# Attention scores of two heads from 64 partitions each, without zero padding of q

### What is the reference?

```python
B, N, DIM = (4, 8192, 1024); H, DH, W = (16, 64, 128)
def attn(x, wq, wkv, wo, bo):                       # x: (32, 2048, 1024), f32
    q = x @ wq
    k, v = jnp.split(x @ wkv, 2, axis=-1)
    qw, kw, vw = map(to_windows, (q, k, v))         # (b*h, n // w, w, dh)
    kw, vw = (add_prev_window(kw), add_prev_window(vw))
    sim = jnp.einsum('bwid,bwjd->bwij', qw, kw) * dh ** -0.5
    sim = jnp.where(causal, neg, sim)               # 128 x 256 for a window
    out = jnp.einsum('bwij,bwjd->bwid', softmax(sim), vw)
    return merge_heads(out) @ wo + bo
def ffn(x, w_gate, w_up, w_down):
    h = silu(fp4_linear(x, w_gate)) * fp4_linear(x, w_up)
    return fp4_linear(h, w_down)                    # inner width 2816
x = x + attn(layernorm(x), ...)
x = x + ffn(layernorm(x), ...)
```

### What was edited?

The two copies of q become one of 128 partitions, which leaves the two heads in their own halves, and the zeroed buffer goes. A score matmul reads 64 partitions alone: 0 to 63 for the first head, 64 to 127 for the second. The two heads of a pair now write to different PSUM banks (a bank holds one head's two windows, where it held one window's two heads), and the mask is added for each head once both windows' scores are issued. `weighted` finds its tiles in the new order.

```diff
-    for off, size in ((A_QZ, 2048), (A_ZK, 128), (A_VZ, 1040)):
+    for off, size in ((A_ZK, 128), (A_VZ, 1040)):
...
     def evac_q(n, bank, col, tok):
-        for j in range(2):
-            t_qe[n] = act.step(lambda e, j=j: e.activation(
-                out=c.b(A_QZ + (n % 2) * 1024 + j * 512, [[1, 512]], j * 64, 64),
-                in_=c.p(col, [[1, 512]], j * 64, 64), func=AF.Copy, scale=0.125),
-                [t_const, t_sim.get((n - 2, 1)), tok])
-        bank_free[bank] = t_qe[n]
+        t_qe[n] = bank_free[bank] = act.step(lambda e: e.activation(
+            out=c.b(A_QZ + (n % 2) * 512, [[1, 512]]), in_=c.p(col, [[1, 512]]),
+            func=AF.Copy, scale=0.125), [t_sim.get((n - 2, 1)), tok])
...
     def scores(n, hf):
...
             for wi in range(2):
                 w = 2 * hf + wi
-                col = PS_S + (2 * hf + wi) * 512
                 here = (cc % 2) * 512 + w * 128
                 for j in range(2):
-                    lhs = c.b(qb + j * 512 + w * 128, [[1, 128]])
-                    out = col + j * 256
+                    def half(off, dims, j=j):
+                        return c.b(off, dims, j * 64, 64)
+                    lhs = half(qb + w * 128, [[1, 128]])
+                    out = PS_S + (2 * hf + j) * 512 + wi * 256
...
                     else:
-                        e.matmul(c.p(out, [[1, 256]]), lhs, c.b(kb + here - 128, [[1, 256]]),
-                                 start=(j == 0), stop=False)
-                ins = e.matmul(c.p(col + order(n, w)[1], [[256, 2], [1, 128]]), c.mask[:],
+                        e.matmul(c.p(out, [[1, 256]]), lhs, half(kb + here - 128, [[1, 256]]),
+                                 start=(wi == 0), stop=False)
+            at = [order(n, 2 * hf + wi)[1] for wi in range(2)]
+            for j in range(2):
+                col = PS_S + (2 * hf + j) * 512
+                ins = e.matmul(c.p(col + at[0], [[256 + at[1] - at[0], 2], [1, 128]]), c.mask[:],
                                bass.AP(c.ident, 0, [[W, 128], [0, 2], [1, 128]]),
                                start=False, stop=True)
...
-                    pt = A_PT + s * 1024 + i * 256
+                    pt = A_PT + s * 1024 + (j * 2 + wi) * 256
```

More of the change, by code:

```diff
@@ L31 @@
 A_QZ = A_XNT + 2 * 4096
-A_KR = A_QZ + 2 * 1024
+A_KR = A_QZ + 2 * 512
 A_VR = A_KR + 8 * 1024
@@ L524, in scores @@
         kb = A_KR + p * 1024
-        qb = A_QZ + (n % 2) * 1024
+        qb = A_QZ + (n % 2) * 512
         def fn(e):
@@ L529, in fn @@
                 w = 2 * hf + wi
-                col = PS_S + (2 * hf + wi) * 512
                 here = (cc % 2) * 512 + w * 128
                 for j in range(2):
-                    lhs = c.b(qb + j * 512 + w * 128, [[1, 128]])
-                    out = col + j * 256
+                    def half(off, dims, j=j):
+                        return c.b(off, dims, j * 64, 64)
+                    lhs = half(qb + w * 128, [[1, 128]])
+                    out = PS_S + (2 * hf + j) * 512 + wi * 256
                     if w == 0 and cc % CPS == 0:
-                        e.matmul(c.p(out, [[1, 128]]), lhs, c.b(A_ZK, [[1, 128]]),
-                                 start=(j == 0), stop=False)
-                        e.matmul(c.p(out + 128, [[1, 128]]), lhs, c.b(kb + here, [[1, 128]]),
+                        e.matmul(c.p(out, [[1, 128]]), lhs, half(A_ZK, [[1, 128]]),
+                                 start=True, stop=False)
+                        e.matmul(c.p(out + 128, [[1, 128]]), lhs, half(kb + here, [[1, 128]]),
                                  start=False, stop=False)
                     elif here == 0:
-                        e.matmul(c.p(out, [[1, 256]]), lhs, c.b(kb, [[896, 2], [1, 128]]),
-                                 start=(j == 0), stop=False)
-                    else:
-                        e.matmul(c.p(out, [[1, 256]]), lhs, c.b(kb + here - 128, [[1, 256]]),
-                                 start=(j == 0), stop=False)
-                ins = e.matmul(c.p(col + order(n, w)[1], [[256, 2], [1, 128]]), c.mask[:],
+                        e.matmul(c.p(out, [[1, 256]]), lhs, half(kb, [[896, 2], [1, 128]]),
+                                 start=(wi == 0), stop=False)
+                    else:
+                        e.matmul(c.p(out, [[1, 256]]), lhs, half(kb + here - 128, [[1, 256]]),
+                                 start=(wi == 0), stop=False)
+            at = [order(n, 2 * hf + wi)[1] for wi in range(2)]
+            for j in range(2):
+                col = PS_S + (2 * hf + j) * 512
+                ins = e.matmul(c.p(col + at[0], [[256 + at[1] - at[0], 2], [1, 128]]), c.mask[:],
                                bass.AP(c.ident, 0, [[W, 128], [0, 2], [1, 128]]),
```

### What did one profiled run look like?

The page is one execution under the profiler, slowest core; times in us unless marked ns, Lnnn a source line. Parts: engine busy times, 40 slices in busy tenths (PEclk is TensorE's granted clock), DMA queues, the critical chain, the costliest instruction groups (busy, mean ns, idle before and its releaser), DMA issues.

```text
span 3359.1 us, 53513 instructions; the slowest of 8 cores (3324.0 to 3359.1 us)
## 1 busy us (share of the span) xinstructions
PE 3012.8 (90%) x16736; PEld 1498.0 (45%) x16736; DVE 2787.1 (83%) x4993; ACT 1620.6 (48%) x3146; POOL 1189.5 (35%) x1912
## 2 busy tenths in 40 slices
PE   2788988888898898518999999999999999999997
PEld 1444444444444454204444444444444444444443
DVE  1888887888887889319999999999999999999994
ACT  3767766666676675214333333343343344334431
POOL 2123222222222322204444444444444444444431
PEclk7899999999999999759999999999999999999999
DMA  9689889888998897666333333333333333333332
GB/s 169 150 183 203 202 192 184 189 191 193 195 193 203 190 200 169 155 134 137 92 92 92 92 92 87 92 92 87 89 92 92 92 92 92 84 92 88 91 80 70
DMA packets 818805, 445.58 MB, mean 133 GB/s; under 512 B 736352, under 2 KB 747616, under 8 KB 818528
## 3 DMA queue, kind: packets, MB, share of 16 engines
q1 hardware_dynamic: 782112, 348.83, 48.8%
q0 software_dynamic: 36416, 93.34, 9.1%
HBM read 186.19 MB, written 84.41 MB: 81 GB/s over the span
## 4 chain that ended last, share of the span: by engine, by line
PE 67%; DVE 10%; DMA 7%; SPq 6%; issue 4%; ACT 4%; POOL 2%; POOLq 0%; ACTq 0%; DVEq 0%
PE ps L911 35%; PE ps L925 18%; PE ps L440 11%; DMA bfar<-bfar 6%; DVE far L555 2%; ACT bfar L563 2%; DVE far L259 1%; SPq L619 1%; SPq L571 1%; ACT bfar L458 1%; DVE far L498 1%; SPq L856 1%; SPq L858 1%; PE ps L544 1%; DVE far L246 1%
## 5 line engine op out<-in xcount | busy, mean ns | idle before, releaser
L911 PE MATMUL ps<-bfar 128*128 128x512 bf16 x6144 | 1264.7, 363 | 96.8 <-DMA bfar<-bfar 91.6
L440 PE MATMUL ps<-bfar 128*128 128x512 bf16 x4096 | 1001.4, 389 | 154.6 <-ACT bfar L458 100.1
L911 PEld LDWEIGHTS ps<-bfar 128*128 128x128 bf16 x6144 | 602.4, 98 | 731.9 <-issue 107.5
L1034 POOL TENSOR_TENSOR bfar<-bfar,far 128x512 bf16<-128x512 bf16 (+1 forms) x512 | 503.2, 1002 | 957.6 <-DVE far L1017 953.8
L925 PE MATMUL ps<-bfar 128*128 128x512 bf16 x2816 | 651.4, 380 | 5.9 <-DVE far L1049 5.9
L440 PEld LDWEIGHTS ps<-bfar 128*128 128x128 bf16 x4096 | 385.8, 100 | 566.7 <-issue 213.3
L949 ACT ACTIVATE far<-ps 128x512 f32<-128x512 f32 (+1 forms) x384 | 214.7, 559 | 852.6 <-PE ps L911 840.2
L563 ACT ACTIVATE bfar<-ps,far 128x256 bf16<-128x256 f32 x1024 | 422.5, 474 | 299.4 <-DVE far L555 295.6
L925 PEld LDWEIGHTS ps<-bfar 128*128 128x128 bf16 x2816 | 276.0, 98 | 327.5 <-issue 10.6
L966 ACT ACTIVATE far<-far 128x512 f32<-128x512 f32 (+1 forms) x512 | 289.8, 599 | 265.0 <-DVE far L1017 265.0
L990 DVE TENSOR_REDUCE far<-far 128x32 f32<-128x512 f32 (+1 forms) x512 | 308.7, 644 | 70.7 <-ACT far L956 70.6
(11 more groups left out here) (68 smaller groups left out, 2753.2 us busy)
## 6 DMA issues: line engine op xcount, KB each, us to landing
far<-x SPq DMA_DIRECT2D x128, 512.0 KB, 5.2
far<-x1s SPq DMA_DIRECT2D x128, 512.0 KB, 3.8
x1s<-far POOLq DMA_DIRECT2D x64, 512.0 KB, 4.0
out<-far POOLq DMA_DIRECT2D x64, 512.0 KB, 3.0
far<-wgate SPq DMA_DIRECT2D x44, 256.0 KB, 4.0
far<-wup SPq DMA_DIRECT2D x44, 256.0 KB, 4.0
bfar<-bfar SPq DMA_TRANSPOSE x700, 3.8
far<-wdown SPq DMA_DIRECT2D x40, 256.0 KB, 3.6
```

The costliest lines, as they stand in the source:

```text
L440: ins = e.matmul(c.p(col, [[1, 512]]), lhs(k), rhs(k), start=(k == 0), stop=(k == 7))
L911: ins = e.matmul(c.p(col, [[1, nw]]), c.b(xo + k * 128, [[1, 128]]), c.b(woff + k * FI + ns, [[1, nw]]), start=(k == 0), stop=(k == 7))
L1034: done_q[sl] = pool.step(lambda e, i=i, dst=dst, psc=psc, pb=pb: e.tensor_tensor(out=c.b(dst, [[16, pb], [1, 16]]), in0=c.b(F_R + i * 512, ...
```

### How long did it take before?

| what | value |
| --- | --- |
| time, median of 3 runs | 3361.32 us (3351.04 to 3403.73) |
| profiled execution: time, span of its slowest core | 3361.15 us, 3359.1 us |
| spans of the 8 cores | 3324.0 to 3359.1 us |
| mean granted clock of TensorE, by core | 0.962 to 0.966 |
| TensorE busy over the span | 3012.8 us (90%) |
| VectorE busy | 2787.1 us (83%) |
| ScalarE busy | 1620.6 us (48%) |

### What was expected?

The prediction took TensorE to pace the attention stage, with VectorE close behind. Overlap -56, switches +30, q's earlier bank release -25 and VectorE +25 summed to -26 us, about 3335 us, range 3295 to 3390.

### Did it help?

The edit saved 0.69% of the run time.

The changed kernel takes 3334.38 us (median of 9 runs, 3329.13 to 3344.87) where the kernel before takes 3361.32 us; the ratio is 0.9931, with a 95% interval of 0.9914 to 0.9948. The ratio says 0.69%, some 23 us, where the medians differ by 27 us: in some executions one die of the chip (four cores) ran at a lower granted clock and took longer, and the ratios leave these out. For two experiments I can give only a median over dies: the median of a die's four cores, over all dies whose cores were granted 0.958 and up.

A forecast was written before the change was run, and what follows sets the result against it.

The forecast's parts named there:

- Step 1: In the attention stage TensorE, busy 268 of 300 us, sets the pace; VectorE is close at 257, ScalarE only 208.
- Step 2: In each scores call both heads' matmuls run side by side, four slots becoming two: 0.44 us a unit, 56 us.
- Step 3: TensorE's array goes from whole rows to halves and back each call: 0.06 us a switch, 30 us in all.
- Step 4: One ScalarE copy frees q's bank sooner; half of TensorE's 42 us wait, some 25 us over the stage, returns.
- Step 5: In the attention stage VectorE's work is unchanged and takes part of the gain, say 25 us.
- The way to the other side: Each array switch exposes 0.17 us plus a 0.1 us weight load: 3418 us; slower than before given a quarter.

### Why the time was right and its reasons were not

**The main cause of the measured gain is the single copy of q on ScalarE, through the place it takes in ScalarE's queue.** The time fell by 0.69% (ratio 0.9931), some 23 us. Four kernels and the traces say where that comes from. With the copy cut in two again and all else as changed, the gain was gone: 3349.7 us against 3349.9 for the kernel before (medians over the chip's halves of four cores, so both lie below the time of the slowest core). With the copy merged and the score matmuls left over whole rows, the ratio was 0.9952. With one copy and behind it another that nobody needs, which keeps ScalarE busy, it was 0.9991 (0.9975 to 1.0007). And without the overlap of the matmuls, a call of `scores` 216 ns longer, it was 0.9961, still more than half of the gain. The traces agree: TensorE's time for a call, from the end of the last projection matmul's slot (the time from one matmul's start to the next one's) to the next projection's first matmul, is 658 ns before and 652 ns after.

**Step 1, TensorE sets the pace of the attention stage: wrong.** It was read from busy time, 268 of 300 us. In two kernels TensorE had some 55 us more to do: with both heads' matmuls on the same 64 rows, so that none overlap, and with two more switches of the array in every call (256 calls, 216 and 218 ns longer). The time rose by some 10 us over the changed kernel's in the first and, as far as six dies can tell, some 16 in the second; TensorE's idle time from 200 to 1300 us fell from 103 to 70 us meanwhile in the first. So here, by the times, between a fifth and three tenths of what TensorE loses reaches the end. ScalarE, at 208 of 300 us, was taken for an engine with slack, but of the 95 us taken out of its queue some 19 to 23 came through, a fifth to a quarter. By the order of the program its exponentials stand between the row maxima and the DMA transposes for which TensorE waits in turn, so its queue lies on the loop from one unit to the next; that is argued, and no kernel took the loop apart.

**Step 2, the overlap of the two heads' matmuls saves 0.44 us a unit, 56 us of TensorE in all: right as a mechanism and in size.** With both heads on the same rows a call took 868 ns, 216 ns more, 0.43 us a unit.

**Step 3, each switch of the array between whole rows and halves costs 0.06 us, 30 us in all: mis-sized.** With the mask added window by window, two more switches in a call cost 218 ns, 109 ns each, so four in a unit are 0.44 us, 56 us in all, which is the overlap's whole gain. In the trace after the change the scores start 99 ns behind the last projection's slot, and the mask about 95 ns late. The estimate took a third of the 0.17 us by which a matmul outlasts its slot; the measured 0.11 us is nearly two thirds of it. The Trainium skill, TensorEngine Tiling (Array Packing), Tiling Modes, says that a change of tiling mode drains TensorE while a change of tile does not. By that, this trace agrees in where the time goes: the two matmuls of a pair start 3 ns apart, and only the changes of mode show the 0.1 us. Whether it is the draining that takes it, no run shows.

**Step 4, the copy returns 25 us by freeing q's bank sooner: near in size, wrong in its way.** TensorE's wait for the copy did fall, from a mean of 34.1 to 20.7 us over the 8 cores from 200 to 1300 us, two fifths where the prediction had half. But with one copy and a busy ScalarE this wait stayed at 20.9 us, and the gain was lost all the same. What counted was that the exponentials behind the copy start 0.746 us sooner (1223 ns from the copy to the next exponential before, 477 after); putting 0.52 us of it back lengthened the stage by 14 of the 18.6 us that the change had taken out.

**Step 5, VectorE eats 25 us of the gain: not shown as a term.** The sum was -56 + 30 - 25 + 25 = -26 us, and the measurement is -23 us (-27 by the medians of all runs). Its terms should have been -56 + 56 on TensorE and about -23 for ScalarE's queue. Nothing measured stands for the 25 us of VectorE; as a term they happened to cancel the 26 us by which the switches were put too low. That the time came out so close is luck.

**The way to the other side, switches of 0.27 us each and a time of 3418 us, did not come about.** It took each switch for the full 0.17 us by which a matmul outlasts its slot, and a weight load of 0.1 us on top; whole switches were 0.109 us. Even at that price the time would probably not have risen by 82 us, as of the 55 us added to TensorE in the kernels above only 10 to 16 came through.

What stays open: whether the 0.2% between the copy alone (0.9952) and the whole change (0.9931) is anything, as their intervals overlap and the changed kernel with its score matmuls in another order, as short a call and the same copy, stands at 0.9943; and how the loop from one unit to the next divides among VectorE, ScalarE and the transposes, which no kernel here took apart.

### What carries over to other kernels?

Reading a matmul from half the rows pays only if enough of them stand between two changes of the array: here two saved slots of 107 ns just paid for two switches of 109 ns. Busy shares do not name the engine that sets the pace when every engine waits for the others within a unit: here 55 us more on the busiest engine, at 89%, cost 10 to 16 us, and 95 us less on one at 69% gave most of 23. Read what an instruction costs an in-order queue from the start of one to the start of the next, not from its mean duration.

### What did the hardware show unasked?

Two copies by ScalarE of 64 partitions each, out of the two halves of one PSUM bank, start 605 ns apart and hold the queue for 1223 ns, while behind one copy of 128 partitions from PSUM the next instruction starts after 477 ns. Half the partitions save nothing of a copy's time, and the first of two halves lets the second start later than the whole lets its follower; why was not tried.

Four matmuls issued as first head, first head, second head, second head still ran in two pairs (starts at 808.280, 808.287, 808.400 and 808.408 us), though with all four on the same rows they took a slot each and 216 ns more. A matmul of one half does not seem to wait behind an earlier one of the other half that cannot start yet. In strict order the second would have to follow the first a slot later and the four would take three slots, 107 ns more a call; the call took 656 ns, 4 ns more than with the heads in alternation. The records do not name the rows, so which of the four ran first is inferred. The Trainium skill, TensorE: Matmul & The Clock Gate, The mechanism, says that matmuls keep to strict program order at their start and end; these starts are hard to fit with that.
